# Gated cross-attention: layer 0's row maxima taken as minima of negated scores

**Profile.** How to read it: one execution, slowest core, us unless ns; L and a number is a source line. 1 busy time by engine, 2 the same in 40 slices (tenths; PEclk the granted TensorE clock), 3 DMA queues, 4 the chain that set the end, 5 groups by cost and what they waited for, 6 DMA issues and landing times.

```text
span 1091.1 us, 19200 instructions
## 1 busy us (share of the span) xinstructions
PE 983.4 (90%) x6613; PEld 790.4 (72%) x6613; DVE 768.0 (70%) x1719; ACT 722.9 (66%) x1554; POOL 379.2 (35%) x509
## 2 busy tenths in 40 slices
PE   5688775465899999999999999999999999999977
PEld 2566563253688888888888888888888888888764
DVE  4877774593476777777767777777677777777775
ACT  3477676453577677777776777777767777777642
POOL 7941210243233325262333435323343532333000
PEclk9689898576699999999999999999999999999998
DMA  4000000302113121221221213121212221112000
GB/s 135 1 2 2 2 2 3 139 0 50 40 41 87 41 56 41 55 68 41 71 56 42 55 41 82 41 71 41 56 41 57 72 51 41 42 40 53 20 1 19
DMA packets 32900, 49.03 MB, mean 45 GB/s; under 512 B 5920, under 2 KB 26656, under 8 KB 32800
## 3 DMA queue, kind: packets, MB, share of 16 engines
q1 hardware_dynamic: 32800, 47.77, 16.8%
HBM read 12.49 MB, written 0.52 MB: 12 GB/s over the span
## 4 chain that ended last, share of the span: by engine, by line
PE 71%; DVE 3%; ACT 1%; issue 1%; DMA 0%; POOL 0%; SPq 0%; DVEq 0%; ACTq 0%
PE PS L971 18%; PE PS L954 12%; PE PS L983 9%; PE PS L991 9%; PE PS L984 9%; PE PS L956 3%; PE PS L1000 2%; PE PS L910 2%; PE PS L912 2%; PE PS L911 2%; PE PS L933 1%; DVE negpart L1679 1%; PE PS L1049 0%; ACT PU L1249 0%; DVE PL L1691 0%
## 5 line engine op out<-in xcount | busy, mean ns | idle before, releaser
L1691 DVE TENSOR_TENSOR PL<-PS,PH 123x512 fp32r<-123x512 f32 (+1 forms) x416 | 284.2, 690 | 190.0 <-ACT PH L1259 187.2
L1259 ACT ACTIVATE PH<-PS 123x512 fp32r<-123x512 f32 (+1 forms) x416 | 246.2, 601 | 213.4 <-PE PS L971 213.4
L971 PEld LDWEIGHTS PS<-ident,PU 128*123 128x123 f32 (+1 forms) x1664 | 237.0, 185 | 54.9 <-issue 24.0
L971 PE MATMUL PS<-ident,PU 128*123 128x128 f32 (+1 forms) x1664 | 261.1, 279 | 3.1 <-ACT PU L1249 2.1
L1679 DVE TENSOR_REDUCE negpart<-PS 128x1 f32<-128x804 f32 x256 | 242.2, 986 | 18.4 <-PE PS L956 17.1
L1249 ACT ACTIVATE PU<-PS,negmax 128x804 f32<-128x804 f32 (+1 forms) x256 | 235.1, 928 | 15.9 <-DVE negmax L1682 15.9
L991 PE MATMUL PS<-PL,CNH 123*128 123x512 f32 (+1 forms) x416 | 192.1, 462 | 0.0
L954 PE MATMUL PS<-KN,QN 64*128 64x402 f32 x768 | 179.5, 368 | 5.1 <-DMA QX<-QN 3.0
L956 PE MATMUL PS<-KX,QX 64*128 64x402 f32 x768 | 178.8, 366 | 0.0
L585 POOL CAST KN<-K 128x402 fp32r<-128x402 f32 x128 | 66.6, 521 | 301.9 <-ACT K L1227 301.9
L954 PEld LDWEIGHTS PS<-KN,QN 64*128 64x128 f32 x768 | 135.5, 190 | 48.9 <-issue 37.3
(11 more groups left out here) (175 smaller groups left out, 1250.2 us busy)
## 6 DMA issues: line engine op xcount, KB each, us to landing
KX<-KN SPq DMA_DIRECT2D x128, 201.0 KB, 3.1
QX<-QN SPq DMA_DIRECT2D x64, 128.0 KB, 2.3
RAW<-in_ctxN SPq DMA_DIRECT2D x4, 832.0 KB, 4.7
RAW<-in_ctxT SPq DMA_DIRECT2D x4, 804.0 KB, 4.4
AT<-in_keys SPq DMA_DIRECT2D x2, 256.0 KB, 3.7
X<-in_x SPq DMA_DIRECT2D x1, 512.0 KB, 5.7
W<-in_w SPq DMA_DIRECT2D x2, 256.0 KB, 4.0
wkraw<-in_wk SPq DMA_DIRECT2D x1, 512.0 KB, 5.2
```

What stands on the lines that cost most here:

```text
L971: last = pe.transpose(PS[0:m, 4 + n % 2, u * P:(u + 1) * P], PU[:, i % 2, u, kt * TK:kt * TK + m], ident[:, :])
L1259: a.activation(PH[0:m, n % 2, :], PS[0:m, 4 + n % 2, :], ACT.Copy).then_inc(s_ph, 1)
L1691: v.tensor_tensor(PL[0:m, n % 2, :], PS[0:m, 4 + n % 2, :], PH[0:m, n % 2, :].bitcast(F32), ALU.subtract).then_inc(s_pl, 1)
```

**Starting point.**

- median of three runs: 1094.91 us (1092.48 to 1096.84)
- the profiled execution's own time: 1092.89 us
- its span in the trace: 1091.1 us
- TensorE busy: 983.4 us (90%)
- VectorE busy: 768.0 us (70%)
- ScalarE busy: 722.9 us (66%)
- GpSimd busy: 379.2 us (35%)
- layer 0's loop of 64 steps: from about 38 to 183 us of the span

**Task.**

```python
def _L0_xattn_ref(x_q, x_kv, indices, W_q, W_kv_down, W_kv_up, W_out):
    q = (x_q @ W_q.T).reshape(b, nq, H, HD)                  # 4 x 256 queries, 16 heads of 8
    c_kv = x_kv @ W_kv_down.T
    c_sel = c_kv[jnp.arange(b)[:, None, None], indices]      # indices drawn from 0 to 255
    kv = (c_sel @ W_kv_up.T).reshape(b, nq, K, 2, H, HD)
    scores = jnp.einsum('bqhd,bqkhd->bqkh', q, k) * SCALE
    attn = jax.nn.softmax(scores, axis=2)
    out = jnp.einsum('bqkh,bqkhd->bqhd', attn, v).reshape(b, nq, d)
    return out @ W_out.T
...
x = x + tanh(g_xattn[0]) * L0_xattn(layernorm(x), ctx, idx, ...)
x = x + tanh(g_ffn[0]) * L0_ffn(layernorm(x), ...)
x = x + tanh(g_xattn[1]) * L1_xattn(layernorm(x), ctx, ctx, ...)
x = x + tanh(g_ffn[1]) * L1_ffn(layernorm(x), ...)
```

**Modification.** The fused operation scales by the negated factor and takes the minimum, so it leaves negated scores in T0 and the negated maximum in nb0. The exponential multiplies its input by -1. The instruction that negated the maxima of a step, the wait ahead of it and its semaphore are gone, and ScalarE waits for the fused operation itself. The last hunk belongs to a branch for picks outside the first 256 keys, which these inputs don't take.

```diff
             def exps0(t, hp):
                 n, u = 8 * t + hp, t % 2
-                a.wait_ge(s_nb, n + 1)
+                a.wait_ge(s_t0, n + 1)
...
                     last = a.activation(P0[:, hp % 2, r, :], T0[:, hp % 2, r, :], ACT.Exp,
-                                        bias=nb0[:, h:h + 1], accum_out=sum0[:, u, h:h + 1])
+                                        scale=-1.0, bias=nb0[:, h:h + 1], accum_out=sum0[:, u, h:h + 1])
...
                 for r in range(2):
                     last = v.tensor_tensor_reduce(T0[:, hp % 2, r, :],
                                                   PS[:, hp % 2, r * KEYS0:(r + 1) * KEYS0],
-                                                  mask[:, t % 2, :], SCALE0, -3e38, ALU.add, ALU.max,
-                                                  mx0[:, 2 * hp + r:2 * hp + r + 1])
+                                                  mask[:, t % 2, :], -SCALE0, 3e38, ALU.add, ALU.min,
+                                                  nb0[:, 2 * hp + r:2 * hp + r + 1])
                 last.then_inc(s_t0, 1)
-                v.wait_ge(s_t0, n + 1)
-                v.tensor_scalar(nb0[:, 2 * hp:2 * hp + 2], mx0[:, 2 * hp:2 * hp + 2], -1.0, None,
-                                ALU.mult).then_inc(s_nb, 1)
...
-                v.tensor_scalar(gbest[:, 1, :], mx0[:, :], 0.0, -3e38, ALU.mult, ALU.add)
+                v.tensor_scalar(gbest[:, 1, :], nb0[:, :], 0.0, -3e38, ALU.mult, ALU.add)
```

More of the change, by code:

```diff
@@ L243, in program @@
         s_qm = sem("masked_q_ready")
-        s_s0, s_t0, s_nb, s_p0, s_pt, s_pts, s_o0, s_rec, s_spr, s_rt, s_rts, s_on0, s_y0 = (
-            sem(n) for n in ("l0_scores", "l0_max", "l0_negmax", "l0_probs", "l0_probsT",
+        s_s0, s_t0, s_p0, s_pt, s_pts, s_o0, s_rec, s_spr, s_rt, s_rts, s_on0, s_y0 = (
+            sem(n) for n in ("l0_scores", "l0_max", "l0_probs", "l0_probsT",
                              "l0_probsT_stored", "l0_out", "l0_recip", "l0_recip_spread",
```

**Forecast.** No single engine was full; a chain through all engines, with the negation as a link, set the loop's pace. Shorter waits were to save 8.5 us: 1094.9 - 8.5 = 1086.4 us, range 1081.5 to 1091.0.

**Effect.** The edit hardly moved the run time (-0.34%).

The changed kernel took 1090.70 us in the median of 22 runs (1087.20 to 1095.55), the kernel before 1094.01 us (1091.69 to 1102.11, 22 runs): a ratio of 0.9966, 95% interval 0.9952 to 0.9981. That is 3.7 us off by the ratio, where 8.5 were forecast. The traced execution of the changed kernel took 1087.20 us (span 1085.4 us), the shortest of its 22 runs.

The account below looks back on a forecast made before the run.

Parts of the forecast that it names:

- the price of a link: Layer 0's loop, ScalarE waiting on the negation: removing it saves 0.21 us per wait, 0.33 where the negation was longer.
- the feared slowdown of 12.8 us: VectorE's 128 fused operations: 0.1 us slower each with a minimum, giving 1099 us; slower by over 0.5% had chance 0.04.
- 39 waits at nearly the whole price: ScalarE's 39 waits in 64 loop steps: 8.2 us saved at the first price, 12.9 at the second; 8.5 taken.
- the gain reaches the end: Behind the loop: everything depends on its result, so the 8.5 us should come off the whole time.

Follow-up runs that it names:

- a second timing: The changed kernel run once more with no edit, against the kernel before: 1089.93 us, ratio 0.9962.
- a first form: Dummy matmuls in TensorE's waits, including one in each tile's third step: changed kernel 1088.21 us, kernel before with the same edit 1090.95 us.

**Why the prediction missed: the right link, but part of the saved waiting came back.**

The change made the kernel 0.34% faster (ratio 0.9966, 0.9952 to 0.9981; a second timing gave 0.9962), about 4 us. The forecast was 8.5 us, and a change within 0.5% had been given a chance of 0.19. The median of 1090.7 us lay inside the range of 1081.5 to 1091.0, at its slow end and partly by luck: the kernel before took 1094.0 us in this comparison, not the 1094.9 from which the sum began, and a range moved by that difference would have ended at 1090.1.

**Held: the price of a link.** Taking out a 0.17 us operation with the wait ahead of it should save 0.21 us where ScalarE waits for it. The stretch from the end of the accumulator's read to ScalarE's start fell from 0.25 to 0.04 us. The fused operation took 421 ns with a minimum as with a maximum, so the feared slowdown of 12.8 us did not come.

**Failed: 39 waits at nearly the whole price.** The prediction took every wait of ScalarE that ended on the negation as time on the chain, 39 in 64 steps of layer 0's loop, allowed little for waits that other engines' work would cut short, and put the sum at 8.5 us. That allowance was too small. ScalarE was busy for 107.8 us in the loop before the change and for 107.7 after it, so the loop can only have become shorter by what ScalarE's idle time lost. Its waits in the loop, for the row maxima and for TensorE's transposes (what waited for what: us in total, times, longest), in the kernel before:

```profile
ACT P L1115 <- DVE nb L1399: 39.3, 39, 3.7
...
ACT P0T L1124 <- PE PS L719: 0.5, 2, 0.3
```

and in the changed kernel:

```profile
ACT P L1115 <- DVE nb L1393: 29.5, 29, 2.9
...
ACT P0T L1124 <- PE PS L719: 4.6, 4, 3.8
```

The waits for the maxima fell by 9.8 us, more than forecast, but those for TensorE rose by 4.1, and the loop became 5.9 us shorter (147.8 to 141.9). That is the main cause of the measured outcome: without the negation ScalarE goes on earlier, until it has to wait for TensorE. Of the 4.1 us, 3.8 lie in one place, where TensorE had itself waited 4.4 us for GpSimd's one-hot columns, with which it counts the third tile's picks. In a second trace of the changed kernel the waits for the maxima fell by 14.9 us and those for TensorE rose by 7.1, and the loop was 7.5 us shorter. Which of the two a wait is put down to can be close (in that trace ScalarE starts at 152.56 us, the maxima are ready at 152.52 and the transposes end at 152.56), so the sum of both kinds is the safer figure. It fell by 5.7 and 7.8 us in these two traces, and by 4.6 and 4.7 in two pairs of traces with short dummy matmuls in either kernel. In a fifth pair, with the one-hots made earlier in either, it fell by 0.8 only, but there the loop of the changed kernel ran at half clock for 59.4 us and the other for 38.7.

In the fourth tile, at full clock in both kernels, nothing came back, and the tile took 15.24 us instead of 16.14, the same in both traces of the changed kernel. Its waits before:

```profile
ACT P L1115 <- DVE nb L1399: 3.4, 5, 1.0
PE PS L719 <- ACT P L1115: 3.2, 3, 1.3
```

and after:

```profile
PE PS L719 <- ACT P L1115: 2.7, 3, 1.2
ACT P L1115 <- DVE nb L1393: 2.5, 4, 0.8
```

ScalarE's waits for the maxima lost the 0.9 us that the tile gained: 0.18 us for each of five waits. It is tempting to count TensorE's idle waits for ScalarE in their place. In the whole loop there were 22 (25.5 us, and 19.2 after the change), and 22 times 0.21 us is 4.6 us, close to the measured 4. But in this tile there were three, which would have given 0.63 us and not 0.90, so that agreement is not shown to be more than chance.

Where TensorE runs at half clock a wait of ScalarE can be worth nothing. One place of the kernel before shows it (timeline around 64 us of the span, granted clock 0.5; L1115 is the exponential, L719 the transposes):

```profile
64.24 0.17 DVE L1399 TENSOR_SCALAR nb<-mx 128x2 f32<-128x2 f32 x1
64.44 0.51 ACT L1115 ACTIVATE P<-T,nb 128x256 f32<-128x256 f32 x1 [1.66 <-DVE nb L1399]
...
64.81 1.39 PE L647 MATMUL PS<-Bm,onehot 64*128 64x32 bf16 x16
...
66.13 1.11 PE L719 MATMUL PS<-ident,P 128*128 128x128 f32 x4
```

ScalarE waits 1.66 us for the negation, but the transposes that need its result come behind TensorE's own counts (L647), which end at 66.20, and they start with no idle ahead of them. An earlier exponential would have waited there. This does not hold wherever the clock is low: in the first tile, at a mean clock of 0.66 to 0.69 in three traces of kernels with the negation and three without, the tile took 20.31 to 20.76 us with it and 19.03 to 19.44 without. And the fifth tile, which gained nothing in the first trace (19.22 to 19.27 us, clock 0.91 before and 0.73 after), took 18.55 in the second, at 0.72. A fit over ten traced loops puts the change at 5.8 us at equal clock, as an estimate.

**Failed in part: the gain reaches the end.** It was argued that all behind the loop depends on its result, so that nothing is lost on the way. In the two traces of the changed kernel the loop was 5.9 and 7.5 us shorter, and layer 1's first maximum came 5.3 and 5.7 us earlier: the stage between took 82.7 us before and 83.7 and 84.5 after. But this stage varied from 82.7 to 86.2 us over ten traces, and on average it was as long with the negation (84.1 us) as without (84.6), so a loss by the change itself is not shown. From layer 1's first maximum to the end it is 823 to 825 us in all.

**Two reasons that did not hold.** In the changed kernel TensorE sat idle for 4.4 us until GpSimd had made its one-hots for the third tile, which looked like the lost gain. With those one-hots made earlier the idle time was gone, but the changed kernel took 1089.0 us and the kernel before, with the same edit, 1093.0: still 4 us apart. The other suspect was TensorE's clock, which falls to half in parts of the loop. Dummy matmuls in TensorE's waits, meant to keep its clock up and so to widen the gap to 5 to 7 us, made both kernels faster by about the same: 1087.7 and 1090.4 us, 2.7 us apart (1088.2 and 1091.0 in a first form that also stood in the changed kernel's way). They did raise the mean clock of the executions, from 0.938 and 0.939 to 0.947 in either kernel, and without them the changed kernel spent as long at half clock as the kernel before, 134 us of the execution on average (34 and 52 executions). So on average the clock took no visible part of the gain.

**Open.** Between 5.8 us in the loop and 3.7 us by the ratio some 2 us are not settled. The runs of the changed kernel spread over 8 us: its five shortest (1087.2 to 1087.9 us) had a mean granted clock (1 is full) of 0.945 or 0.946, its five longest (1093.8 to 1095.6) one of 0.931 to 0.939. In a straight-line fit over 86 executions of the two kernels each microsecond at half clock goes with 0.19 us of time. Why the clock falls more often in some executions was not isolated. The traced execution was the shortest of the 22, and the 5.7 us between it and the traced execution of the kernel before would have been too large an estimate of the change (2.1 to 5.3 us by the interval). The Trainium skill, "TensorE: Matmul & The Clock Gate", Part 1, says that the monitor's window runs on its own, so that the same kernel meets it at another phase from run to run. The clocks above do differ between executions of one kernel; no run shows the phase itself.

**What to carry to other kernels.**

A wait that ends on an instruction is not all gained when the instruction goes: the engine may next wait for something else. Here ScalarE's waits for the maxima fell by 9.8 us and its waits for TensorE rose by 4.1. Where the engine's busy time stays the same, compare all of its waits, before and after, and not only those on the link that was removed. In a loop that goes round several engines, removing and adding a link are not the same size: the removed one gave about 4 us, a second one cost 15. Where TensorE's clock changes in the loop, one trace measures the execution as much as the change; compare stretches that had the same clock in both, and the mean clocks of many executions.

**What was not expected of the hardware.**

Adding work to TensorE made both kernels faster. Short dummy matmuls (0.28 us each in the trace, the median), placed in its waits in six of eight tiles, took the kernel before from 1096.9 to 1090.4 us (ratio 0.9949, 0.9933 to 0.9965), more than the change itself did, and the changed kernel to 0.9917 of the kernel before. The seventh tile of the kernel before took 17.33 us at a clock of 0.90, and 16.04 us at 1.00 with the dummies in it. By the Trainium skill, "TensorE: Matmul & The Clock Gate", Part 1, the clock follows how busy TensorE has been. That tile agrees, and so does the mean over the executions (116 us at half clock with the dummies, 134 without), while the traced loop shows little of it (29.3 us with, 32.5 without). At 0.19 us for each microsecond at half clock the 18 us are worth about 3.4, an estimate, of the 5 to 6 us that the dummies gave the kernel before. The edit also lets `turn0` wait in another order, and what part of the gain that has was not tried.

A longer chain cost more than its links: with a second small operation in each step ScalarE's waits for the maxima rose from 39.3 to 54.9 us, the time at half clock in the loop from 32.5 to 65.7 us, and the fit puts only 8.4 of the 16.6 us that this loop grew at the link itself, most of the rest at the clock.
